# Expert stage of a transformer kernel: a ring of five PSUM banks, a Gelu for each bank, logits copied once and turned on TensorE, another order

### Which function is being tuned?

```python
xn = rms_norm(layernorm(x), gamma_x)
se = rms_norm(slot_embeds, gamma_slot)                # 8 experts x 64 slots = 512 slots, width 128
logits   = einsum('bsd,etd->bset', xn, se)
dispatch = softmax(logits, axis=1)                    # over the tokens of one sequence
slots    = einsum('bsd,bset->betd', xn, dispatch)
h        = gelu(slots @ w1, approximate=False)        # hidden width 512
combine  = softmax(logits.reshape(b, s, e * t), axis=-1)   # over the slots
out      = einsum('bnd,bsn->bsd', (h @ w2).reshape(b, e * t, d), combine)
x        = x + out
```

### What does the change do?

Bank 6 joins banks 0 to 3 in a ring of five. Each `hidden` matmul waits for the Gelu that last read its own bank, and each bank has a Gelu of its own. The logits are computed once, copied from PSUM to SBUF by ACT; the row maximum and the combine Exp read that copy, and the transposed form is made from it by TensorE transposes. `KVB` takes over what `TURN` held. PE, ACT and DVE run a new order, with the layer norm a turn earlier, and the turns are written out one after another in place of the loop. On DVE the operations stay the same and each gets a function of its own; the order in a turn becomes `disp_max(g+1)`, `ch_copy(g-1)`, `xw_copy(g+1)`, `ln_stats(g+4)`, `disp_sum(g+1)`, `rms(g+3)`, `disp_rec(g+1)`, `norms(g+4)`, `chT_copy(g-1)`, `combT_copy(g+1)`, `disp_out(g+1)`, `comb_max(g+2)`, `disp_copy(g+1)`, `update(g-1)`, `comb_rec(g+1)`. The diff of the rest, cut:

```diff
@@ names @@
-        MISC, TURN = bank[5], bank[6]
+        l_sb = sb("l_sb", [P, SLOTS])
+        MISC = bank[5]
+        RING = bank[0:4] + [bank[6]]
+        def moe_slot(g, k, b):
+            return BG * (NK * g + k) + b
@@ moe_pe @@
             def norm_T(g):
+                at_least(pe, "m_dsub", g)
                 pe.wait_ge(s["m_xr"], g + 1)
-                at_least(pe, "x_upd", 2 * G + g - 3)
-                pe.transpose(KVB[:, 0:P], xr[:], ident[:]).then_inc(s["m_xrT_mm"], 1)
+                pe.transpose(MISC[:, 0:P], xr[:], ident[:]).then_inc(s["m_xrT_mm"], 1)
+            def logits(g):
+                at_least(pe, "x_upd", 2 * G + g - 3)
+                pe.wait_ge(s["m_xrT"], g + 1)
+                pe.matmul(KVB[:, :], xrT[:, g % 2], seT[:], start=True, stop=True).then_inc(s["m_lg_mm"], 1)
-            def logits_T(g, par):
+            def logits_T(g):
                 at_least(pe, "m_dT", g)
-                pe.wait_ge(s["m_xrT"], g + 1)
+                pe.wait_ge(s["m_lg_sb"], g + 1)
                 for k in range(NK):
-                    mm = pe.matmul(MISC[:, k * P:(k + 1) * P], seT[:, k * P:(k + 1) * P], xrT[:, par], start=True, stop=True)
+                    mm = pe.transpose(MISC[:, k * P:(k + 1) * P], l_sb[:, k * P:(k + 1) * P], ident[:])
                 mm.then_inc(s["m_lgT_mm"], 1)
-            def x_w1(g, par):
-                pe.wait_ge(s["m_dsub"], g + 1)
+            def x_w1(g):
+                pe.wait_ge(s["m_xrT"], min(g + 2, G))
...
             def turn_comb(g):
+                pe.wait_ge(s["m_lg_sb"], min(g + 2, G))
                 pe.wait_ge(s["m_c"], g + 1)
...
-            def hidden(g, par, k):
+            def hidden(g, k):
                 if k == 0:
-                    for done in ("m_dT", "m_cT", "m_xw"):
-                        pe.wait_ge(s[done], g + 1)
-                at_least(pe, "m_h", NK * g + k)
+                    pe.wait_ge(s["m_dT"], g + 1)
+                    pe.wait_ge(s["m_xw"], g + 1)
                 for b in range(BG):
                     own = slice(b * S, (b + 1) * S)
-                    mm = pe.matmul(bank[b][:, :], disp[own, par, k * P:(k + 1) * P], xw[own, par], start=True, stop=True)
-                mm.then_inc(s["m_h_mm"], 1)
+                    n = moe_slot(g, k, b)
+                    at_least(pe, "m_h", n - len(RING) + 1)
+                    pe.matmul(RING[n % len(RING)][:, :], disp[own, g % 2, k * P:(k + 1) * P], xw[own, g % 2],
+                              start=True, stop=True).then_inc(s["m_h_mm"], 1)
-            def combine(g, par, k):
-                pe.wait_ge(s["m_h"], NK * g + k + 1)
+            def combine(g, k):
+                pe.wait_ge(s["m_h"], moe_slot(g, k + 1, 0))
...
-            def body(g, par, near):
+            def body(g, near):
                 now, nxt, prev = near(0), near(1), near(-1)
                 if now:
-                    hidden(g, par, 0)
-                if prev:
-                    combine(g - 1, 1 - par, 3)
+                    hidden(g, 0)
                 if nxt:
-                    x_w1(g + 1, 1 - par)
+                    x_w1(g + 1)
+                if near(2):
+                    logits(g + 2)
+                if prev:
+                    turn_ch(g - 1)
+                if now:
+                    hidden(g, 1)
+                    combine(g, 0)
+                if nxt:
                     turn_comb(g + 1)
-                if prev:
-                    turn_ch(g - 1, nxt)
                 if now:
-                    hidden(g, par, 1)
-                    combine(g, par, 0)
-                if prev:
-                    project_out(g - 1)
-                if now:
-                    hidden(g, par, 2)
-                    combine(g, par, 1)
+                    hidden(g, 2)
+                    combine(g, 1)
                 if nxt:
                     turn_disp(g + 1)
+                if now:
+                    hidden(g, 3)
+                if prev:
+                    project_out(g - 1)
                 if near(2):
-                    logits(g + 2, par, prev)
+                    logits_T(g + 2)
                 if now:
-                    hidden(g, par, 3)
-                    combine(g, par, 2)
-                if near(2):
-                    logits_T(g + 2, par)
+                    combine(g, 2)
+                    combine(g, 3)
                 if near(3):
                     norm_T(g + 3)
...
-            pipeline(pe, body, 3, 1)
+            moe_turns(body)
+        def moe_turns(body):
+            for g in range(-4, G + 1):
+                body(g, lambda k: 0 <= g + k < G)
@@ moe_act @@
+            def logits_copy(g):
+                act.wait_ge(s["m_lg_mm"], g + 1)
+                at_least(act, "m_cmax", g)
+                at_least(act, "m_lgT_mm", g)
+                at_least(act, "m_c", g)
+                nc.scalar.copy(l_sb[:], KVB[:, :]).then_inc(s["m_lg_sb"], 1)
             def gelu(g, k):
-                act.wait_ge(s["m_h_mm"], NK * g + k + 1)
                 at_least(act, "m_ch_mm", NK * g + k - 1)
-                nc.scalar.activation(h_act[:, k % 2].rearrange("p b n -> p (b n)"), scores_ps[:].rearrange("p b n -> p (b n)"),
-                                     ACT.Gelu).then_inc(s["m_h"], 1)
-            def body(g, par, near):
+                for b in range(BG):
+                    n = moe_slot(g, k, b)
+                    act.wait_ge(s["m_h_mm"], n + 1)
+                    nc.scalar.activation(h_act[:, k % 2, b], RING[n % len(RING)][:, :], ACT.Gelu).then_inc(s["m_h"], 1)
-            def body(g, par, near):
+            def body(g, near):
                 if near(1):
-                    exps(g + 1)
+                    comb_exp(g + 1)
+                if near(2):
+                    norm_T(g + 2)
+                if near(1):
+                    disp_exp(g + 1)
                 if near(0):
-                    for k in range(NK):
+                    gelu(g, 0)
+                if near(2):
+                    logits_copy(g + 2)
+                if near(0):
+                    for k in range(1, NK):
                         gelu(g, k)
-                if near(3):
-                    norm_T(g + 3, 1 - par)
-            pipeline(act, body, 3, 1)
+            moe_turns(body)
```

More of the change, by code:

```diff
@@ L121, in perceiver @@
             f_dn_mm x_moved fw_r identb_sb m_clip se_clip c_gbs xkeep f_r f_r2
-            m_xw""".split()
+            m_xw m_lg_sb""".split()
         s = {n: sem(n) for n in names}
@@ L1018, in x_w1 @@
-            def x_w1(g, par):
-                pe.wait_ge(s["m_dsub"], g + 1)
-                pe.matmul(MISC[:, :], xrT[:, par], w1[:], start=True, stop=True).then_inc(s["m_xw_mm"], 1)
+            def x_w1(g):
+                pe.wait_ge(s["m_xrT"], min(g + 2, G))
+                if g + 1 == G:
+                    pe.wait_ge(s["m_dsub"], G)
+                pe.matmul(MISC[:, :], xrT[:, g % 2], w1[:], start=True, stop=True).then_inc(s["m_xw_mm"], 1)
             def turn_comb(g):
+                pe.wait_ge(s["m_lg_sb"], min(g + 2, G))
@@ L1023, in turn_comb @@
                 pe.wait_ge(s["m_c"], g + 1)
                 for k in range(NK):
-                    mm = pe.transpose(TURN[:, k * P:(k + 1) * P], comb[:, k * P:(k + 1) * P], ident[:])
+                    mm = pe.transpose(KVB[:, k * P:(k + 1) * P], comb[:, k * P:(k + 1) * P], ident[:])
                 mm.then_inc(s["m_cT_mm"], 1)
[L1028 to L1034, removed]
@@ L1036, in turn_disp @@
             def turn_disp(g):
+                at_least(pe, "m_chT", g - 1)
                 pe.wait_ge(s["m_d"], g + 1)
-                pe.wait_ge(s["m_xw"], g + 1)
                 for k in range(NK):
@@ L1054, in combine @@
-            def combine(g, par, k):
-                pe.wait_ge(s["m_h"], NK * g + k + 1)
+                    n = moe_slot(g, k, b)
[4 more added lines that the diff above has]
+                pe.wait_ge(s["m_h"], moe_slot(g, k + 1, 0))
                 if k == 0:
+                    pe.wait_ge(s["m_cT"], g + 1)
@@ L1057, in combine, with turn_ch @@
                     at_least(pe, "m_ch", g)
                 for b in range(BG):
-                    mm = pe.matmul(bank[7][32 * b:32 * b + 32, :], combT[:, par, k, 32 * b:32 * b + 32], h_act[:, k % 2, b],
+                    mm = pe.matmul(bank[7][32 * b:32 * b + 32, :], combT[:, g % 2, k, 32 * b:32 * b + 32], h_act[:, k % 2, b],
                                    start=(k == 0), stop=(k == NK - 1), skip_group_check=True)
                 mm.then_inc(s["m_ch_mm"], 1)
+            def turn_ch(g):
+                pe.wait_ge(s["m_xw"], min(g + 3, G))
+                pe.wait_ge(s["m_ch"], g + 1)
+                for j in range(KH):
+                    mm = pe.transpose(MISC[:, j * P:(j + 1) * P], ch[:, j * P:(j + 1) * P], ident[:])
+                mm.then_inc(s["m_chT_mm"], 1)
@@ L1063, in project_out @@
             def project_out(g):
+                pe.wait_ge(s["m_cT"], min(g + 3, G))
```

(155 more changed lines are left out.)

### What did one profiled run look like?

One profiled execution on the slowest core, in us unless ns is written; L12 is line 12 of the kernel. 1 busy time (PEld: TensorE's weight loads), 2 busy tenths in 40 slices (PEclk: granted clock), 3 DMA queues, 4 the chain that ended last, 5 costly groups with the idle time before them and its releaser, 6 DMA issues. The chain is left out here.

```text
span 1066.6 us, 28728 instructions
## 1 busy us (share of the span) xinstructions
PE 904.3 (85%) x8490; PEld 599.5 (56%) x8490; DVE 708.6 (66%) x2031; ACT 714.6 (67%) x1845; POOL 350.0 (33%) x814
## 2 busy tenths in 40 slices
PE   6999999997788757898988887899999999784443
PEld 5777777775677632333333332677777777452111
DVE  3777777775788555545455541577777777587886
ACT  4888888884354425767676674588888888433555
POOL 2444444443666420001010000244454544431110
PEclk9999999998899888999999999799999999755555
DMA  6111111110000000000000000111111110000000
GB/s 209 37 34 34 35 34 39 34 34 11 2 0 0 1 1 1 1 1 0 0 0 0 0 1 1 31 35 34 35 37 35 34 34 21 1 1 0 1 20 20
DMA packets 23543, 22.70 MB, mean 21 GB/s; under 512 B 2241, under 2 KB 22849, under 8 KB 23377
## 3 DMA queue, kind: packets, MB, share of 16 engines
q1 hardware_dynamic: 23504, 22.22, 6.7%
HBM read 21.16 MB, written 1.05 MB: 21 GB/s over the span
## 5 line engine op out<-in xcount | busy, mean ns | idle before, releaser
L443 ACT ACTIVATE probs<-scores_ps,neg_max 128x257 f32<-128x257 f32 x512 | 238.1, 477 | 23.3 <-DVE neg_max L519 23.2
L519 DVE TENSOR_REDUCE neg_max<-scores_ps 128x1 f32<-128x257 f32 x512 | 183.4, 416 | 27.1 <-PE scores_ps L287 24.7
L1125 ACT ACTIVATE probs<-scores_ps 128x2048 f32<-128x2048 f32 x64 | 120.2, 1878 | 80.2 <-PE scores_ps L1051 80.0
L294 PE MATMUL bank<-cols_first,probs 128*128 128x128 f32 x1024 | 143.7, 277 | 1.3 <-DVE x_all L562 0.7
L223 POOL TENSOR_SCALAR veps<-mv 128x1 f32<-128x1 f32 x96 | 21.4, 223 | 342.8 <-DVE mv L217 342.8
L294 PEld LDWEIGHTS bank<-cols_first,probs 128*128 128x128 f32 x1024 | 115.0, 141 | 20.0 <-issue 17.1
L443 ACT ACTIVATION_READ_ACCUMULATOR probs<-scores_ps,neg_max 128x1 f32 x512 | 104.9, 205 | 0.0
L287 PE MATMUL scores_ps<-kT,q_bd 32*128 32x257 f32 x1024 | 93.2, 434 | 4.6 <-ACT probs L443 4.6
L1051 PE MATMUL scores_ps<-xw,disp 32*128 32x512 f32 x512 | 78.2, 682 | 19.3 <-ACT probs L1125 19.3
L1059 PE MATMUL bank<-probs,combT 128*32 128x512 f32 x512 | 72.4, 640 | 1.0 <-ACT probs L1125 1.0
L652 POOL TENSOR_TENSOR vl_bd<-vl,last_mask 16x512 f32<-16x512 f32 x32 | 40.3, 1258 | 94.9 <-PE bank L332 94.9
(11 more groups left out here) (219 smaller groups left out, 2027.7 us busy)
## 6 DMA issues: line engine op xcount, KB each, us to landing
ctxT<-in_ctx_main SPq DMA_DIRECT2D x128, 128.0 KB, 2.0
cols_last<-in_cols_last SPq DMA_DIRECT2D x1, 1057.0 KB, 9.9
x_all<-in_x SPq DMA_DIRECT2D x1, 960.0 KB, 7.1
cols_moe<-in_cols_moe SPq DMA_DIRECT2D x1, 769.0 KB, 6.5
cols_self<-in_cols_self SPq DMA_DIRECT2D x1, 646.0 KB, 8.2
out_x<-x_all SPq DMA_DIRECT2D x1, 512.0 KB, 2.9
out_x<-x_all SPq DMA_DIRECT2D x1, 384.0 KB, 2.6
cols_first<-in_cols_first SPq DMA_DIRECT2D x1, 371.0 KB, 3.0
```

Source lines behind the costliest of these rows:

```text
L294: mm = pe.transpose(PTB[k][:, c * P:(c + 1) * P], probs[:, b, c, k * P:(k + 1) * P], ident[:])
L443: nc.scalar.activation(probs[:, b, c, :], bank[c][:, 0:KM + 1], ACT.Exp, bias=neg_max[:, b, c:c + 1], scale=1.0, accum_out=row_sum[:, b, c ...
L519: dve.tensor_reduce(neg_max[:, b, c:c + 1], bank[c][:, 0:KM + 1], AX.X, ALU.max, negate=True).then_inc(s["mx_sb"], 1)
L1125: nc.scalar.activation(h_act[:, k % 2].rearrange("p b n -> p (b n)"), scores_ps[:].rearrange("p b n -> p (b n)"), ACT.Gelu).then_inc(s["m_ ...
```

### What were the times without the change?

| what | value |
|---|---|
| median of 3 runs | 1068.31 us (1064.76 to 1072.68) |
| profiled execution, its own time | 1068.42 us |
| its span | 1066.6 us |
| mean granted TensorE clock | 0.899 |
| busy in the span: PE, PEld, DVE, ACT, POOL | 904.3, 599.5, 708.6, 714.6, 350.0 us |

### Did it help?

Run time went down by 3.4%.

The changed kernel takes 1032.1 us (median, 1029.6 to 1032.2) against 1067.1 us before: ratio 0.9659, 95% interval 0.9618 to 0.9701. Its profiled execution took 1032.15 us, with a span of 1030.3 us and a mean granted clock of 0.899, as before.

The account below looks back on a forecast made before the run. The PE-ACT exchange was taken to bound each group. ACT's 16.7 - 4.9 + 2.8 = 14.6 us (PE 14.4) plus 1.2 lost waiting gave 15.8, so 0.9 x 16 = 14 us gained: 1054 us, range 1032 to 1078.

Parts of the forecast that it names:

- a bound of 14.6: Expert stage, ACT's time per group after the change: 16.7 - 4.9 + 2.8 = 14.6 us, a ceiling of 33 us gained.
- 1.2 lost in waiting: Expert stage: PE and ACT wait for each other around PE's side work, about 1.2 us a group, making 15.8 us.
- one group exchanged work between PE and ACT badly: Expert stage: ACT waits for PE's refill, 4.9 us a group; release by bank and a fifth bank remove most.
- a short Gelu costs ACT 0.61 us: Gelus on ACT: four short ones take 2.44 us instead of 1.88, adding 2.2 us a group.
- PE needs 14.4 us a group: PE in the expert stage: about 15.0 us busy of a 16.7 us group, less 0.5 us for the logits.
- The term for the logits: Logits on PE (L1008): turning them drops eight 0.29 us matmuls to four, 0.5 us less a group.
- the way to a slower kernel: PE's queue: side work slides behind waiting hidden matmuls, group 17.6 us, 1082 us in all; slower by over 1%: 0.17.
- the clock is a small, open term: Granted clock, 0.91 in every other window: a straight sequence may hold it up or not; effect called small.
- a group took 16.7 us before the change: Expert stage before the change, 395.9 to 660.1 us: 16 groups of about 16.7 us each.

### Why the prediction had the direction right and the size wrong

The prediction was 1054 us, 14 us less than before; measured were 1032.1 us, 36 us less. The main cause of the gain, 28 of the 36 us: each matmul of a hidden block waits only for its own bank, in a ring with one bank to spare, and the new order puts that block early enough to use it. With one wait for a whole block in its place and all else of the change kept, the kernel took 1061.1 us. With the release in a ring of four banks it took 1046.8, with the fifth bank 1032.1. By the ratios (0.992, 0.9797, 0.9659 of 1067 us) the order and the rest bring about 8 us, the release 13, the fifth bank 15. With one long Gelu for a block in the new order the kernel took 1056.3 us, so against that form ring and release are worth 24 us.

The forecast for a group was 15.8 us, a bound of 14.6 and 1.2 lost in waiting. Measured were 14.41: a bound of some 13.6 and 0.8 lost. The difference of 1.4 us in 16 groups is the 22 us by which the gain was missed. Step by step:

- **That one group exchanged work between PE and ACT badly, and that the release repairs it: right.** ACT's idle time ahead of a block of Gelus fell from 1.22 us (57.4 over 47) to about 0.44 (22.2 over 50). But the release isn't enough. In the old order, with four banks, it gained nothing (1069.0 us, ratio 1.0026): the last hidden matmul still needed the last Gelu, and PE's queue held the combine behind it. The wait of 1.18 us ahead of the second block showed up inside it, as 2.37 us for 1.14 us of work.
- **That a short Gelu costs ACT 0.61 us, so four cost 2.44, and ACT bounds the group at 14.6: the step that failed first.** One lasts 0.605 us, but the next starts 0.49 us after it (550.62 and 551.11), and four in a row take 2.06 us. I took a duration for a rate. The split costs 0.18 us a block, not 0.56, and ACT's share of a group is 12.85 us (14.41 less 0.97 and 0.59 idle) where I had 14.6. Put right alone, this would have left the 14.4 that I had for PE as the bound, and a gain of some 18 us. The Trainium skill has such an overlap: "ScalarE: Activation LUTs", section "What ACT_TABLE_LOAD costs", gives 186 ns + 0.833 ns a column for an ACTIVATE with immediate scale and bias and says that back-to-back ACTIVATEs overlap by about 93 ns. An estimate from that page is 0.52 us for 512 columns; the trace's 0.49 decides.
- **That PE needs 14.4 us a group: too much, by 0.8, and it is PE that bounds the group.** I took 15.0 us of work from a mean group of before and 0.5 off for the logits. In the kernel before, a group in which the clock stays up lasts 16.25 us, with PE idle for 1.04 and 1.03, so PE works for 14.2. The mean also held groups of 17.9 us with matmuls at half the clock (1.77 and 1.94 us for blocks that take 1.14 and 1.07). With one long Gelu in the new order, PE's group less its idle time was 15.92 - 2.1 = 13.8 us. It is nearer 13.6, an estimate: records of matmuls that follow each other overlap (one of 0.66 us starts at 559.92, the next block at 560.50), and that overlap of 0.08 us is missing at each of the three idle stretches. The term for the logits was about right: 0.46 us of PE time a group, 5.9 us in all.
- **That 1.2 us a group is lost where the two engines wait for each other: 0.8 was.** The group is 14.41 us, 0.8 above PE's 13.6. It is the time in which hidden matmuls wait for a Gelu, seen in the point below. With ACT at 12.85 the two engines are not as close as I had them.
- **That staggered hidden matmuls could hold PE's queue (the way to a slower kernel): real, and small.** The second block takes 1.80 us and the fourth 1.32, against 1.14. That is 0.84 us a group, not 1.8, and it is the 0.8 of the point above.
- **That the clock is a small, open term, put at nothing: wrong.** It was at about 0.91 in every other window of 20 us in the middle of the stage, and is 1.00 from 420 to 620 us now. A drop cost 1.7 us (groups of 17.9 against 16.25); five of the 14 intervals between groups were that long, and one was 20.6 us, near the start. The kernel with one wait for a block has groups of 16.28 us, like those of before without a drop, and is still 8 us faster; its clock doesn't fall in the middle of the stage. That is the clock's share, as near as these runs give it; the other 28 us fit the fall of a group from 16.25 to 14.41 (29 us in 16). I had asked whether the loop holds the clock down: it doesn't, with the turns written out the kernel before took 1070.3 us and the drops stayed.
- **That a group took 16.7 us before the change: a slip.** The stage's 264.2 us over 16 groups are 16.5. By my own terms the gain would then have been 11 us and not 14.

What stays open: which move within the new order matters most wasn't tried, nor was a ring of six. That the idle stretch makes the clock fall is inferred, not isolated.

### What carries over to other kernels?

A finer wait pays where the order of the queue lets the buffers come free before the waiting block's turn, and more with a buffer to spare: here the finer wait alone gave 0, in the new order 13 us, and one bank more 15 us again. The Trainium skill, in "Perfetto Trace Analysis", section "Optimizing Scalar/DVE Operations", says that breaking up instructions may let work finish sooner where ScalarE isn't saturated but causes bubbles elsewhere; here that held only together with the release, as short Gelus behind a whole-block wait took 1061.1 us against 1056.3 with long ones. Cost a split instruction by the time between starts, not by its duration, and take busy time from windows at full clock.

### What did the runs show of the hardware?

In the middle of the stage the granted clock did not go by how busy PE was over 20 us. Before the change PE was busy 17.8 us of 20 with the drop and 17.9 without. Just ahead of a drop it had 0.83 us of work in 3 us (567 to 570), in two idle stretches of 1.04 and 1.18 us close together, and the clock stood at 0.50 (1.2 GHz) soon after. In the kernel with one wait for a block PE was busy only 16.9 us of 20, with a longest idle stretch of 1.26 us, but it had 1.74 us of work in the 3 us around it (549 to 552), and the clock stayed at 1.00 (2.4 GHz). So neither the sum of the idle time nor its longest stretch tells the two apart; that the nearness of two stretches does is inferred. It isn't enough by itself either: the next group of the kernel before had 0.93 us of work in 3 us, and ran on at 1.00.

```profile
585.00:586.00 1.00, 0.21 (x2) 0.00 (x0) 1.00 (x2) 0.99 (x2) 0.00 (x0) 1.00 0.00 0
586.00:587.00 1.00, 0.63 (x4) 0.42 (x4) 0.19 (x2) 1.00 (x1) 0.00 (x0) 1.00 0.00 0
587.00:588.00 1.00, 0.09 (x4) 0.10 (x4) 1.00 (x2) 0.85 (x1) 0.00 (x0) 1.00 0.00 0
```

The Trainium skill, "TensorE: Matmul & The Clock Gate", section "What's actually happening", says that the gate is set by how busy PE has been recently. The drop behind the 0.83 us of work and the steady clock behind the 1.74 us agree with it.

Matmuls of the four sequences, 32 rows each, run beside each other: eight instructions take 1.14 us together, where two instructions over the full 128 rows take 1.12.
